# Sandwich transformer block with NF4 weights: where the attention products and the quantisation of a weight chunk stand in a step of the attention loop

**Profiler page.** How to read it: one execution, slowest core, us unless ns; L and a number is a source line. 1 busy time by engine, 2 the same in 40 slices (tenths; PEclk the granted TensorE clock), 3 DMA queues, 4 the chain that set the end, 5 groups by cost and what they waited for, 6 DMA issues and landing times.

```text
span 1568.6 us, 29882 instructions
## 1 busy us (share of the span) xinstructions
PE 1527.9 (97%) x7572; PEld 1080.9 (69%) x7572; DVE 1230.7 (78%) x3031; ACT 876.1 (56%) x1950; POOL 489.9 (31%) x598
## 2 busy tenths in 40 slices
PE   6989999999999999999999999999979999999997
PEld 5866666666666666666666666666648888888886
DVE  6989999999999999999999999999974552444413
ACT  4556676666666766666667666666633432222211
POOL 0244444444444444444444444444410000000000
PEclk9989999999999999999999999999989999999998
DMA  8732322223223223232232222322423301010000
GB/s 283 244 118 67 93 64 78 82 64 84 75 67 92 64 73 87 64 84 75 67 93 64 79 81 64 87 73 68 116 77 82 81 21 41 0 53 0 27 1 27
DMA packets 110226, 119.91 MB, mean 76 GB/s; under 512 B 36977, under 2 KB 80113, under 8 KB 110193
## 3 DMA queue, kind: packets, MB, share of 16 engines
q1 hardware_dynamic: 109904, 118.71, 26.5%
q10 hardware_dynamic: 288, 0.79, 0.1%
HBM read 97.36 MB, written 22.02 MB: 76 GB/s over the span
## 4 chain that ended last, share of the span: by engine, by line
PE 92%; DVE 5%; DMA 1%; ACT 1%; SPq 1%; issue 1%; DVEq 0%; ACTq 0%
PE banks L392 17%; PE banks L495 15%; PE banks L394 15%; PE banks L393 15%; PE banks L481 15%; PE banks L504 3%; PE banks L470 2%; PE banks L474 2%; PE banks L473 2%; PE banks L472 2%; PE banks L471 2%; PE banks L526 1%; PE banks L516 1%; DMA x_all<-x_dram 1%; DMA m_rows<-m_st 1%
## 5 line engine op out<-in xcount | busy, mean ns | idle before, releaser
L893 POOL TENSOR_TENSOR w_neg<-below,w_neg 128x256 f32<-128x256 f32 x396 | 351.2, 887 | 327.0 <-DVE below L968 321.7
L797 ACT ACTIVATE prob<-banks,negmax 128x512 f32<-128x512 f32 x512 | 355.6, 694 | 172.9 <-DVE negmax L1208 169.5
L778 ACT ACTIVATE prob_t<-banks 128x512 f32<-128x512 f32 x512 | 307.3, 601 | 165.0 <-PE banks L481 150.7
L1208 DVE TENSOR_REDUCE negmax<-banks 128x1 f32<-128x512 f32 x512 | 348.2, 680 | 8.5 <-PE banks L394 3.3
L481 PEld LDWEIGHTS banks<-ident,prob 128*128 128x128 f32 x2048 | 249.7, 140 | 112.5 <-issue 52.9
L481 PE MATMUL banks<-ident,prob 128*128 128x128 f32 x2048 | 310.4, 274 | 1.4 <-ACT prob_t L778 1.4
L495 PE MATMUL banks<-prob_t,c_now 128*64 128x512 f32 x1024 | 247.7, 605 | 0.0
L392 PE MATMUL banks<-kv_lo,qe_hi 128*128 (+1 forms) x512 | 243.5, 476 | 4.0 <-DVE qe_lo L926 4.0
L394 PE MATMUL banks<-kv_hi,qe_hi 128*128 (+1 forms) x512 | 202.3, 395 | 0.0
L393 PE MATMUL banks<-kv_hi,qe_lo 128*128 (+1 forms) x512 | 201.3, 393 | 0.0
L972 DVE TENSOR_TENSOR w_pos<-w_pos,above 128x256 f32<-128x256 f32 x462 | 191.2, 414 | 2.3
(11 more groups left out here) (123 smaller groups left out, 2204.1 us busy)
## 6 DMA issues: line engine op xcount, KB each, us to landing
m_now<-m_rows SPq DMA_DIRECT2D x64, 512.0 KB, 3.3
inv_sum<-inv_row SPq DMA_DIRECT2D x128, 128.0 KB, 3.0
w_in<-w_ffn_dram SPq DMA_DIRECT2D x66, 128.0 KB, 2.7
dq<-w_out SPq DMA_DIRECT2D x66, 128.0 KB, 2.6
m_rows<-m_st SPq DMA_DIRECT2D x16, 512.0 KB, 3.9
c_now<-c_rows SPq DMA_DIRECT2D x64, 128.0 KB, 2.5
dq_in<-dq SPq DMA_DIRECT2D x22, 256.0 KB, 2.8
wn_in<-wq_nope_dram SPq DMA_DIRECT2D x16, 256.0 KB, 3.8
```

Source lines behind the costliest of these rows:

```text
L778: act.activation(m["prob_t"][:, u, s, :, t * P:(t + 1) * P], bank(4 + tau % 2).rearrange("p (j q) -> p j q", j=TB), ACT.Copy).then_inc(pro ...
L797: act.activation(m["prob"][:, tau, :], bank(tau % 4), ACT.Exp, bias=m["negmax"][:, tau:tau + 1], accum_out=m["rowsum"][:, u, tau:tau + 1]) ...
L893: pool.tensor_tensor(m["w_neg"][:, :], m["below"][:, i, :], m["minus1"][:, :] if i == 0 else m["w_neg"][:, :], ALU.add).then_inc(pool_step, 1)
L1208: dve.tensor_reduce(m["negmax"][:, tau:tau + 1], bank(tau % 4), AX_X, ALU.max, negate=True).then_inc(max_done, 1)
```

**Starting point.**

| what | value |
|---|---|
| median of 3 runs | 1574.19 us (1572.75 to 1574.67) |
| the profiled execution, its time | 1571.51 us |
| its span in the trace | 1568.6 us |
| PE busy | 1527.9 us (97%) |
| DVE busy | 1230.7 us (78%) |
| ACT busy | 876.1 us (56%) |
| POOL busy | 489.9 us (31%) |
| chain that ended last | PE 92%, DVE 5%, DMA 1%, ACT 1% |

**Reference program.**

```python
# x: (4, 512, 512), 32 heads, Q_LORA 192, KV_LORA 64, QK_NOPE 128, QK_ROPE 64, V_HEAD 128
x = x + layernorm(attention(layernorm(x)))
x = x + layernorm(ffn(layernorm(x)))

# attention: q and kv come out of low-rank projections; k = [k_nope, k_rope shared by the heads]
scores = jnp.einsum('bhqd,bhkd->bhqk', q, k) / np.sqrt(Q_HEAD)
attn = jax.nn.softmax(scores, axis=-1)
out = jnp.einsum('bhsv,Hv->bsH', jnp.einsum('bhqk,bhkv->bhqv', attn, v), Wo) + bo

# ffn: w1, w2, w3 (1376 x 512 and 512 x 1376) are first quantised and dequantised
def nf4_quant_dequant(w):                       # in blocks of 64
    absmax = jnp.max(jnp.abs(flat), axis=1, keepdims=True)
    normalized = flat / jnp.where(absmax == 0, 1.0, absmax)
    bounds = (NF4_CODE[:-1] + NF4_CODE[1:]) * 0.5        # 15 bounds
    idx = jnp.searchsorted(bounds, normalized)
    return (NF4_CODE[idx] * absmax).reshape(shape)
out = jnp.einsum('bsh,dh->bsd', silu(gate) * up, dq3)
```

**Patch.**

- TensorE makes all four parts of `attend` of step n - 1 in one visit in slot 4 of step n. `values` moves from slot 3 to slot 2, the first query product of the next step from slot 4 to slot 3.
- DVE makes the 15 comparisons of a chunk in one run in slot 4, behind one semaphore count, into seven buffers `below`, seven `above` and `w_pos` (`above` had two buffers). Its seven additions to `w_pos` follow in slots 4 to 7. POOL's additions begin when the run has ended.
- DVE's other work on chunks and on the attention output moves by some slots (see `step`), ScalarE's `queries_hi` from slot 5 to slot 4.
- In the prelude the chunk work is placed anew, and some buffers lie at other addresses.

```diff
@@ -96,9 +96,10 @@
     ])
     staged = put(shared, [
         ("m_st", [P, 2, 2, 2, 2, P], F32R),
+        ("wk_in", [P, HP, 2, C], F32), ("wq_hi", [P, HT, 2 * P], F32R),
+        ("above", [P, POS - 1, CH], F32),
         ("xt_hi", [P, 2, HT, S], F32R), ("xt_lo", [P, 2, HT, S], F32R),
-        ("wn_in", [P, HP, 2, 2 * P], F32), ("wk_in", [P, HP, 2, C], F32), ("wr_in", [P, HP, 2, 2, ROPE], F32),
-        ("wq_hi", [P, HT, 2 * P], F32R), ("wq_lo", [P, HT, 2 * P], F32R), ("wkv_lo", [P, HT, P], F32R),
+        ("wn_in", [P, HP, 2, 2 * P], F32), ("wkv_lo", [P, HT, P], F32R),
     ])
     kept = put(KEPT_AT, [
         ("q_bias", [P, NH], F32),
@@ -107,7 +108,7 @@
         ("qb", [P, TOK], F32R),
     ])
     quant = put(kept, [
-        ("w_in", [P, 2, CH], F32), ("w_n", [P, CH], F32), ("below", [P, NEG, CH], F32), ("above", [P, 2, CH], F32),
+        ("w_in", [P, 2, CH], F32), ("w_n", [P, CH], F32), ("below", [P, NEG, CH], F32),
         ("w_neg", [P, CH], F32), ("w_pos", [P, 2, CH], F32), ("w_out", [P, 2, CH], F32), ("w_max", [P, 2, CH // BLK], F32),
         ("w_safe", [P, CH // BLK], F32), ("w_rcp", [P, CH // BLK], F32), ("minus1", [P, CH], F32),
     ])
@@ -123,6 +124,7 @@
         ("wkv", [P, HT, P], F32), ("bv", [P, NH], F32),
         ("x_all", [P, NT, H], F32), ("x_norm", [P, TB, H], F32),
         ("kv_f", [P, S], F32), ("wkv_hi", [P, HT, P], F32R), ("bqc", [P, 2], F32), ("bkvc", [P, 1], F32),
+        ("wq_lo", [P, HT, 2 * P], F32R), ("wr_in", [P, HP, 2, 2, ROPE], F32),
         ("bqn", [P, NH], F32), ("bqr", [P, NH], F32),
         ("st1", [P, TB, 6], F32), ("mv1", [P, TB, 2], F32), ("sd1", [P, TB], F32), ("rs1", [P, TB], F32), ("eps1", [P, 1], F32), ("fence1", [P, 1], F32), ("root1", [P, 1], F32),
     ])
@@ -195,8 +197,8 @@
         bvs_done, dve_consts, rope_bias = sem("bvs_done"), sem("dve_consts"), sem("rope_bias")
 
         chunk_in, chunk_out = ([sem(f"{n}{u}") for u in range(2)] for n in ("chunk_in", "chunk_out"))
-        scaled, below_done, above_done, pos_done, pool_step, chunk_done = (
-            sem(n) for n in ("scaled", "below_done", "above_done", "pos_done", "pool_step", "chunk_done"))
+        scaled, above_done, added, pool_step, chunk_done = (
+            sem(n) for n in ("scaled", "above_done", "added", "pool_step", "chunk_done"))
 
         m_loaded, c_loaded, wv_loaded = (
             [sem(f"{n}{u}") for u in range(2)] for n in ("m_loaded", "c_loaded", "wv_loaded"))
@@ -540,19 +542,16 @@
                     tok = bass.ds((n // PAIRS) * S, S)
                     three(bank(t), (m["qe_hi"][:, s, t * P:(t + 1) * P], m["qe_lo"][:, s, t * P:(t + 1) * P]),
                           (m["kv_hi"][:, tok], m["kv_lo"][:, tok])).then_inc(score_psum, 1)
-                    if tau == 1 and not (isinstance(n, int) and n < 2):
-                        attend(n - 2, u, 2)
-                        attend(n - 2, u, 3)
                     if not (first and tau < 4):
                         transposes(k - 4, (tau + 4) % 8)
-                    if tau == 6 and not first:
-                        attend(n - 1, 1 - u, 0)
-                        attend(n - 1, 1 - u, 1)
+                    if tau == 4 and not first:
+                        for j in range(TB):
+                            attend(n - 1, 1 - u, j)
                     if tau == 0:
                         queries(n, 1, u)
-                    if tau == 3 and not (isinstance(n, int) and n < 2):
+                    if tau == 2 and not (isinstance(n, int) and n < 2):
                         values(n - 2, u, bank(7))
-                    if tau == 4 and not last:
+                    if tau == 3 and not last:
                         queries(n + 1, 0, 1 - u)
                     if last and 3 <= tau < 3 + TB:
                         if tau == 3:
@@ -578,8 +577,6 @@
             step(NP - 1, 1, last=True)
             for tau in range(4, 8):
                 transposes(8 * (NP - 1) + tau, tau)
-            attend(NP - 2, 0, 2)
-            attend(NP - 2, 0, 3)
             turn_weights(0, 0)
             turn_weights(0, 1)
             pe.wait_ge(probt_done, 8 * NP - 1)
@@ -801,7 +798,7 @@
                     if tau == 2 and last:
                         act.wait_ge(bvs_done, 1)
                         sum_of_heads(0)
-                    if tau == (4 if early else 5) and not last:
+                    if tau == 4 and not last:
                         queries_hi(2 * n + 2, 0, 1 - u)
 
             step(0, 0, first=True)
@@ -886,13 +883,14 @@
 
             def chunk(n, u):
                 for i in range(NEG):
-                    pool.wait_ge(below_done, NEG * n + i + 1)
+                    if i == 0:
+                        pool.wait_ge(above_done, n + 1)
                     after(pool, pool_step, (NEG + 1) * n + i)
                     if i == 0:
                         after(pool, chunk_done, n)
                     pool.tensor_tensor(m["w_neg"][:, :], m["below"][:, i, :],
                                        m["minus1"][:, :] if i == 0 else m["w_neg"][:, :], ALU.add).then_inc(pool_step, 1)
-                pool.wait_ge(pos_done, n + 1)
+                pool.wait_ge(added, (POS - 1) * (n + 1))
                 pool.wait_ge(pool_step, (NEG + 1) * n + NEG)
                 pool.tensor_tensor(m["w_neg"][:, :], m["w_neg"][:, :], m["w_pos"][:, u, :], ALU.add).then_inc(pool_step, 1)
                 pool.wait_ge(pool_step, (NEG + 1) * n + NEG + 1)
@@ -945,32 +943,32 @@
 
             def chunk_scale(n, u):
                 dve.wait_ge(scaled, 4 * n + 3)
-                after(dve, pos_done, n)
+                after(dve, above_done, n)
                 dve.tensor_tensor(blocks(m["w_n"][:, :]), blocks(m["w_in"][:, u, :]),
                                   m["w_rcp"][:, :].unsqueeze(2).to_broadcast((P, CH // BLK, BLK)),
                                   ALU.mult).then_inc(scaled, 1)
 
-            def level(n, u, i):
-
-
-                if i == 0:
-                    dve.wait_ge(scaled, 4 * n + 4)
-                    after(dve, chunk_done, n - 1)
-                to = m["w_pos"][:, u, :] if i == 0 else m["above"][:, i % 2, :]
-                if i in (1, 2):
-                    after(dve, pos_done, n)
-                if i >= 3:
-                    dve.wait_ge(above_done, (2 * POS - 2) * n + 2 * i - 3)
-                dve.tensor_scalar(to, m["w_n"][:, :], BOUNDS[NEG + i], STEPS[NEG + i],
-                                  ALU.is_gt, ALU.mult).then_inc(above_done, 1)
-                if i < NEG:
-                    after(dve, pool_step, (NEG + 1) * (n - 1) + i + 1)
-                    dve.tensor_scalar(m["below"][:, i, :], m["w_n"][:, :], BOUNDS[i], STEPS[i],
-                                      ALU.is_gt, ALU.mult).then_inc(below_done, 1)
-                if i >= 1:
-                    dve.wait_ge(above_done, (2 * POS - 2) * n + 2 * i)
-                    dve.tensor_tensor(m["w_pos"][:, u, :], m["w_pos"][:, u, :], m["above"][:, i % 2, :],
-                                      ALU.add).then_inc(above_done if i < POS - 1 else pos_done, 1)
+            def compare(n, u):
+
+                dve.wait_ge(scaled, 4 * n + 4)
+                after(dve, chunk_done, n - 1)
+                after(dve, added, (POS - 1) * n)
+                after(dve, pool_step, (NEG + 1) * (n - 1) + NEG)
+                for i in range(NEG):
+                    last = dve.tensor_scalar(m["below"][:, i, :], m["w_n"][:, :], BOUNDS[i], STEPS[i],
+                                             ALU.is_gt, ALU.mult)
+                for i in range(POS):
+                    to = m["w_pos"][:, u, :] if i == 0 else m["above"][:, i - 1, :]
+                    last = dve.tensor_scalar(to, m["w_n"][:, :], BOUNDS[NEG + i], STEPS[NEG + i], ALU.is_gt, ALU.mult)
+                last.then_inc(above_done, 1)
+
+            def add_level(n, u, i):
+                if i == 1:
+                    dve.wait_ge(above_done, n + 1)
+                else:
+                    dve.wait_ge(added, (POS - 1) * n + i - 1)
+                dve.tensor_tensor(m["w_pos"][:, u, :], m["w_pos"][:, u, :], m["above"][:, i - 1, :],
+                                  ALU.add).then_inc(added, 1)
 
 
             dve.memset(m["eps1"][:, :], EPS).then_inc(dve_consts, 1)
@@ -1041,48 +1039,49 @@
                 chunk_reciprocal(n)
                 chunk_scale(n, n)
 
-            def levels(b, of):
-                if b in (1, 2):
-                    for i in of:
-                        level(0, 0, HP * (b - 1) + i)
-
             def prelude(b):
                 more = b + 1 < B
-                if not more:
-                    begin_chunk(1)
-                    for i in range(3):
-                        level(1, 1, i)
                 projection_lo(b, 0)
                 if more:
                     normalise_x(b + 1)
+                else:
+                    compare(1, 1)
                 m_lo(HP * b + 2)
                 projection_lo(b, 1)
                 if more:
```

(58 more changed lines are left out.)

**Effect.** Run time went up by 5.9%.

The changed kernel takes 1666.38 us, the kernel before 1574.43 us beside it (medians of 4 runs each): a ratio of 1.0589, 95% interval 1.0571 to 1.0608. It is 92 us slower. The profiled execution has a span of 1664.0 us (1568.6 before), PE busy 93% (97%), DVE 77%, ACT 52%, POOL 28%.

What follows compares the result with a forecast made beforehand. The prediction took TensorE to set the pace of the attention steps; a net 0.2 us a step, 12 us over 62 steps, plus 1 to 2 us behind the last step, led to 1561 us, range 1545 to 1579.

Steps and rivals of the forecast that it cites:

- TensorE sets the pace, DVE follows close behind: Attention steps: chain of waits 92% PE, one step 16.55 us; DVE busy for 78% of the span.
- One visit less saves 0.25 us a step: TensorE's attention products: going in and out of a visit costs about 0.25 us, so one less saves 15 us over 62 steps.
- 0.2 us behind the visit go too: TensorE's slot behind a visit takes 1.35 us against 1.14 elsewhere; these 0.2 us a step could go as well.
- The upper comparisons fall from 369 to 280 ns, 0.6 us of DVE a step: DVE's comparisons in one run beside idle POOL save 7 x 0.09 us, off TensorE's path while DVE keeps up.
- The run of 3 us puts DVE behind, which gives back up to 0.4 us: 15 comparisons delay DVE up to slot 2's second query, wanted a slot earlier by TensorE; up to 0.4 us a step lost.
- The net is 0.2 us a step: Attention steps, gains less what is given back: 0.2 us of 16.5, over 62 steps 12 us.
- 1 to 2 us at the end of the steps: Behind the last step, half of the last step but one's attention products drop out, saving 1 to 2 us more.
- The other side: DVE's backlog makes TensorE wait 0.7 us or more; step 16.8 us, kernel about 1590 us; chance of slower 0.14.

**Why the kernel became slower and the prediction was wrong.**

The prediction was 1561 us, 0.8% faster; the kernel takes 1666.4 us, 5.9% slower than 1574.4.

**Main cause.** DVE's seven additions to `w_pos` now run beside an unbroken row of POOL additions, and four of the seven in a step are held until the POOL addition under way has ended. They took 412 ns in the mean before and take 631 ns, 1.5 us more of DVE a step, and the step grew by 1.41 us, from 16.50 to 17.91. With the one edit that POOL begins only when DVE's additions are done, they took 420 ns, the step 16.52 us, and the kernel 1584.0 us, against 1571.8 us for the kernel before beside it. That returns 82 us, and the loss falls from 92 us to 12. The Trainium skill has this rule in "SBUF — State Buffer", section "Who interferes with whom": a DVE instruction with two inputs in SBUF contends with a GpSimd instruction that reads SBUF. The runs agree: in the changed kernel only the additions stretched, while the normalisation into `ctx`, with one input in PSUM and POOL at work beside it, took 1034 ns, against 1085 ns before, where POOL was idle. With POOL's row put behind the additions it met `w_safe` instead, a DVE operation of 128x4 that reads SBUF twice: its mean rose from 163 to 369 ns, far less in all, as there is one in a step.

**Why a longer addition reaches the end.** DVE has to go from the maximum of slot 4 through the run, the second query, the additions and the maxima to the `qe_lo` of slot 2. TensorE needs that for the query product of slot 3 and makes it and the scores of slot 4 before DVE can go on. It is a ring, as three lines of the changed kernel show:

```profile
705.78 0.75 DVE L924 SCALAR_TENSOR_TENSOR qe_lo<-banks,bias_now,qe_hi 128x512 fp32r<-128x512 f32 x1 [0.35 <-ACT qe_hi L672]
...
706.72 0.49 PE L472 MATMUL banks<-qa_lo,m_now 128*128 x1 [0.63 <-DVE qe_lo L924]
...
708.87 0.69 DVE L1204 TENSOR_REDUCE negmax<-banks 128x1 f32<-128x512 f32 x1 [1.06 <-PE banks L396]
```

The 2.3 us from the end of `qe_lo` (706.53) to the maximum of slot 4 (708.87) lie on TensorE and the other 17.9 - 2.3 = 15.6 us of the step on DVE. Cutting two additions from 256 columns to 4, with POOL out of the way, brought the step from 16.52 to 16.32 us and the kernel from 1584.0 to 1570.0 us (a part of the quantised values is left out there). So time taken off DVE does shorten the step, though by 0.20 us only of the 0.5 us that the two additions gave (0.42 to 0.16 us each).

**The prediction's steps, one by one.**

- *TensorE sets the pace, DVE follows close behind.* Right for the kernel before. The prediction did not ask what in the change would lengthen DVE's own work.
- *One visit less saves 0.25 us a step.* About right as TensorE's own work. One visit of 3.58 us in place of two of 1.87 is 0.16 us, and ahead of the two visits of the kernel before there were gaps of about 0.17 and 0.09 us more than between other slots, of which one is left. The step without waits is about 16.0 us, an estimate. But it is not to be had alone: with the new attention order alone, and the old comparisons, the kernel took 1698.8 us. DVE then stood idle for 2.7 us in each visit, waiting for new scores.
- *0.2 us behind the visit go too.* The slot behind it went from 1.35 to 1.16 us. Right.
- *The upper comparisons fall from 369 to 280 ns, 0.6 us of DVE a step.* Right: 284 ns. What was read as 0.09 us on each of seven was in the main one comparison in a step, 0.5 us longer than the others.
- *The run of 3 us puts DVE behind, which gives back up to 0.4 us.* This step failed. It priced the additions at their old length, and the step grew by 1.41 us. With the additions out of POOL's way the waits came to 0.5 us a step (16.5 us against the estimate of 16.0 of TensorE's own work), a little above the bound and enough to use up both gains, so that the step was as long as before; a kernel faster than before would not have come of it even then. The missing term was 7 x 0.22 = 1.5 us for the additions. The prediction read POOL as something that holds comparisons only, and so saw the gain of taking the comparisons away from POOL and not that the additions took their place. In the kernel before the cost of sharing was 7 x 0.09 us a step on the comparisons; now it is 7 x 0.22 us on the additions.
- *The net is 0.2 us a step.* The terms do not give it: 0.25 and 0.2 less the full 0.4 are 0.05 us, or 3 us over the steps. The 12 us took the loss at less than its bound without a reason.
- *1 to 2 us at the end of the steps.* At most 0.5: from the last maximum to the end of the span it was 423.5 us before and 423.0 after.
- *Nothing was allowed for the prelude and the first steps.* With POOL's additions put behind DVE's the step was that of before, and the span still 11.9 us longer. In the changed kernel the first score matmul starts at 89.4 us, where it started at 85.8; TensorE then waited 2.9 us for the transfer of the second step's query bias, wanted a slot earlier, and 2.5 us for a copied tile. Its granted clock was 0.82 between 100 and 120 us, where the kernel before had 1.00 (between 80 and 100 us it was 0.84 against 0.76): right behind the second wait it was 0.50, the lower of its two levels, from 109.2 to 113 us. How these share the loss was not measured. In the kernel with POOL's additions behind DVE's the first score matmul came at 92.4 us, so that 3 of its 12 us are a cost of that edit itself.
- *The other side was put at 1590 us with a chance of 0.14.* It named the right kind, DVE's backlog, and 16 of the 92 us.

**The two halves need each other.** The attention order alone took 1698.8 us and the run of comparisons alone 1812.2 us (in that one TensorE stood 2.3 us a step with all score banks full, at a granted clock of 0.92); together they took 1666.4. As the traces read, the run fills the time in which the long visit leaves DVE without scores; its idle time before the maxima was 1.1 us a step in the changed kernel. Putting only the query product back behind the visit took 1718.0 us.

**What to carry to other kernels.**

When DVE work is moved away from POOL's, ask what lands beside POOL in its place: here DVE's additions, with both inputs in SBUF, were held by POOL's as the comparisons had been, and a POOL row without gaps cost each of them 0.22 us in the mean and 0.44 at most. Start POOL's row where DVE works on PSUM: there it cost the maxima and `ctx` nothing. And before making a long visit of TensorE that produces nothing for the other engines, look for other work that they can do in just that time: without it the visit cost 2 us a step here.

**What the runs showed of the hardware.**

An addition of 128x256 on DVE that began with 0.37 us or more left of a POOL addition ended 0.28 or 0.29 us after it (180 of 180 between 300 and 1100 us of the changed kernel); one that began with 0.08 us or less left took its usual 0.41 us (135 of 135). The longest took 851 ns, where 412 is the mean without this. POOL's own additions took 828 ns beside DVE's, and 733 ns beside maxima and PSUM work. In the kernel before, with DVE and POOL interleaved, the comparison was the one that was held (820 ns beside a POOL addition from 703.99 to 704.76 us, 0.15 us after whose end it ended) and between 300 and 1100 us no addition was (none over 0.5 us): which operation pays depends on which one comes while POOL is at work.
